# The last two layers of a recommendation tower: examples on partitions, and one VectorE operation for the scores

## The diff under test

Second layer: `h1` becomes the stationary operand and `w2s` the moving one, one matmul of 256 columns per chunk in place of two of 128; the examples then lie on partitions, for which ScalarE puts the bias `b2`, spread over all partitions, into the sums first. Third layer: one VectorE operation takes the maximum with 0, multiplies by `w3` (spread as well) and sums along the row into a column of `ycol`; each tile's column is stored by its own DMA. TensorE spreads `b2` and `w3` once, in pass 3, and ScalarE copies them out. The dense sums of the last tile are put into the banks by four ScalarE copies, ahead of the first layer's matmuls. The rest: two GpSimd memsets and one VectorE product change place or size, the last shuffle goes ahead of the last block of `top1`, and `top2(NT - 2, ...)` goes ahead of the last transposes.

```diff
+        rep = wl[:, 6, :]
+        ycol = sb("ycol", [P, NT])
...
-            sp.wait_ge(y_ready, NT)
-            sp.dma_start(out, yrow[:, :]).then_inc(stored, 16)
-            sp.wait_ge(stored, 16)
+            for t in range(NT):
+                sp.wait_ge(y_ready, t + 1)
+                sp.dma_start(out[:, t * TILE:(t + 1) * TILE].rearrange("o b -> b o"), ycol[:, t:t + 1]
+                             ).then_inc(stored, 16)
+            sp.wait_ge(stored, 16 * NT)
...
             pool.memset(zx[:, :], 0.0).then_inc(cleared, 1)
             pool.wait_ge(cleared, 1)
+            pool.memset(zx[96:97, :], 1.0).then_inc(cleared, 1)
+            pool.wait_ge(cleared, 2)
             pool.memset(mx[:, :, :], 0.0).then_inc(cleared, 1)
-            pool.wait_ge(cleared, 2)
-            pool.memset(tt[:, :, PR + 1], 1.0).then_inc(cleared, 1)
...
-                if u == 0:
-                    pool.memset(zx[96:97, :], 1.0).then_inc(cleared, 1)
...
-            def top1_dense():
-                ...
-                for o in range(KH):
-                    pe.matmul(h1_sums(t, o), pa("ident"), dsum[:, o, t * TILE:(t + 1) * TILE], start=True, stop=False,
-                              skip_group_check=True)
...
             def top2(t, c):
...
-                for o in range(H2 // P):
-                    mm = pe.matmul(h2_sums(t, o), w2s[:, c, o * P:(o + 1) * P], h1[:, c, :],
-                                   start=(c == 0 and (o == 0 or t == NT - 1)), stop=(c == KH - 1),
-                                   skip_group_check=True)
...
-            def top3(t):
-                pe.wait_ge(h2_ready, t + 1)
-                ...
+                mm = pe.matmul(h2_sums(), h1[:, c, :], w2s[:, c, :], start=False, stop=(c == KH - 1),
+                               skip_group_check=True)
+                if c == KH - 1:
+                    mm.then_inc(h2_done, 1)
+
+            def last_weights():
+
+                pe.wait_ge(setup_a, AS["wx"])
+                for i, (col, n) in enumerate((("b2", H2 // P), ("w3", H2 // P))):
+                    for o in range(n):
+                        mm = pe.matmul(ph[:, i * H2 + o * P:i * H2 + (o + 1) * P],
+                                       pb(col)[:, o:o + 1].broadcast_to([P, P]), pa("ident"),
+                                       start=(i == 0 and o == 0), stop=True, skip_group_check=True)
+                mm.then_inc(setup_pe, 1)
...
                 if i == NU:
                     top1(NT - 2, 2)
-                    top1(NT - 2, 3)
                 if 0 <= i - 1 < NU and not (inner and k == 2):
                     shuffle(i - 1)
+                if i == NU:
+                    top1(NT - 2, 3)
...
-                if 0 < t and k == 2:
-                    top3(t - 1)
...
-            top1_dense()
             top2(NT - 2, 0)
             top2(NT - 2, 1)
+            top2(NT - 2, 2)
+            top2(NT - 2, 3)
             z_transpose_last(0)
             z_transpose_last(1)
             z_transpose_last(2)
-            top2(NT - 2, 2)
-            top2(NT - 2, 3)
             top1_last(0)
             top1_last(1)
-            top3(NT - 2)
             top1_last(2)
...
-            top3(NT - 1)
...
-            def relu2(t):
-                act.wait_ge(h2_done, t + 1)
-                for o in range(H2 // P):
-                    last = act.activation(h2[:, o, :], ph[:, o * P:(o + 1) * P], ACT.Relu,
-                                          bias=pb("b2")[:, o:o + 1])
-                last.then_inc(h2_ready, 1)
+            def put_b2(t):
+                if t == 0:
+                    act.wait_ge(setup_a, AS["rep"])
+                else:
+                    act.wait_ge(y_ready, t)
+                act.activation(h2_sums(), rep[:, 0:H2], ACT.Copy).then_inc(b2_put, 1)
+
+            def put_dense(o):
+                t = NT - 1
+                ...
+                act.activation(h1_sums(t, o), dsum[:, o, t * TILE:(t + 1) * TILE], ACT.Copy).then_inc(dense_put, 1)
+
+            def rep_copy():
+                act.wait_ge(setup_pe, PES["rep"])
+                act.activation(rep[:, :], ph[:, :], ACT.Copy).then_inc(setup_a, 1)
...
-                if 0 < t and k == 2:
-                    relu2(t - 1)
+                    put_b2(t - 1)
...
+            def score(t):
+                if t == 0:
+                    dve.wait_ge(setup_a, AS["rep"])
+                dve.wait_ge(h2_done, t + 1)
+                if t:
+                    dve.wait_ge(y_ready, t)
+                dve.scalar_tensor_tensor(out=h2[:, :], in0=h2_sums(), scalar=0.0, in1=rep[:, H2:2 * H2],
+                                         op0=ALU.max, op1=ALU.mult, accum_out=ycol[:, t:t + 1]).then_inc(y_ready, 1)
...
+            def ones_column():
+                dve.memset(tt[:, :, PR + 1], 1.0).then_inc(ones_set, 1)
...
             def spread_wsi_rest():
-                done("sel", spread(range(CHUNKS[1][0], NCH)))
+                for c in range(CHUNKS[1][0], NCH):
+                    last = spread([c])
+                done("sel", last)
```

More of the change, by code:

```diff
@@ L174, in build @@
         oinv = sb("oinv", [P, 1])
-        yrow = wl[0:1, 6, :]
+        rep = wl[:, 6, :]
+        ycol = sb("ycol", [P, NT])
         zs = [dts[:, i, :].rearrange("p (g b) -> p g b", b=TILE) for i in range(2)]
@@ L179, in build @@
         h1 = wl[:, 2, :].rearrange("p (o b) -> p o b", b=TILE)
-        h2 = wl[:, 3, 0:H2].rearrange("p (o b) -> p o b", b=TILE)
+        h2 = wl[:, 3, 0:H2]
         zn = wl[:, 4, 0:USED]
@@ L195, in build @@
                               "ld_bs", "cleared"))
+        ones_set = sem("ones_set")
         ld_wl = [sem(f"ld_wl{h}") for h in range(2)]
@@ L216, in build @@
                              "zn_ready", "znt_done", "znt_ready"))
-        h1_done, h1_ready, h2_done, h2_ready, y_done, y_ready = (
-            sem(n) for n in ("h1_done", "h1_ready", "h2_done", "h2_ready", "y_done", "y_ready"))
+        h1_done, h1_ready, h2_done, y_ready = (
+            sem(n) for n in ("h1_done", "h1_ready", "h2_done", "y_ready"))
         stored = sem("stored")
         bias_put = sem("bias_put")
-        znt_part, h2_half = sem("znt_part"), sem("h2_half")
+        znt_part, dense_put, b2_put = sem("znt_part"), sem("dense_put"), sem("b2_put")
         def kof(u):
@@ L230, in h1_sums, with h2_sums @@
             if t == NT - 1:
-                return (pq[:, 0:P], pw[0][:, 0:P], pw[1][:, 0:P], pv[:, 0, 0:P])[o]
+                return (pq[:, 2 * P:3 * P], pw[0][:, 0:P], pw[1][:, 0:P], pv[:, 0, 0:P])[o]
             return ph[:, o * P:(o + 1) * P]
[L234 to L238, removed]
+        def h2_sums():
+            return ph[:, 0:H2]
         def zt_last(c):
@@ L262, in build @@
         PES = numbered(
-            "wsct", "g", "x", "g31", "bs", "xt", "xs", "wx")
+            "wsct", "g", "x", "g31", "bs", "xt", "xs", "wx", "rep")
         AS = numbered(
             "table", "wsce", "xstd", "xn", "xt", "xs", "xrows", "wx0", "wx",
-            "m0", "m1", "m2", "m3")
+            "m0", "m1", "m2", "m3", "rep")
         @block.sync
@@ L395, in gram @@
                     pe.wait_ge(setup_a, AS["xt"])
-                    pe.wait_ge(cleared, 3)
+                    pe.wait_ge(ones_set, 1)
                     pe.wait_ge(dense_ready, KH)
@@ L437, in flat_linear @@
                         pe.wait_ge(setup_a, AS["wx"])
-                        pe.wait_ge(cleared, 4)
+                        pe.wait_ge(cleared, 3)
                     pe.matmul(po[:, :], zx[:, t * TILE:(t + 1) * TILE], mw[:, g, :], start=False, stop=True
@@ L470, in top1 @@
                     mm = pe.matmul(h1_sums(t, o), w1s[:, c, o * P:(o + 1) * P], znt[:, c, :],
-                                   start=(c == 0), stop=(c == KD - 1), skip_group_check=True)
+                                   start=(c == 0 and o == 0), stop=(c == KD - 1), skip_group_check=True)
                 mm.then_inc(h1_done, 1)
@@ L476, in top1_last @@
                 t = NT - 1
+                if c == 0:
+                    pe.wait_ge(dense_put, KH)
                 if c < KD - 1:
@@ L489, in top2 @@
                 pe.wait_ge(h1_ready, t + 1 if t < NT - 1 else t + c + 1)
+                if c == 0:
+                    pe.wait_ge(b2_put, t + 1)
                 if t == 0 and c == 0:
                     pe.wait_ge(ld_w2, 16)
-                if t == NT - 1 and c == 0:
-                    pe.wait_ge(y_ready, t)
-                for o in range(H2 // P):
-                    mm = pe.matmul(h2_sums(t, o), w2s[:, c, o * P:(o + 1) * P], h1[:, c, :],
-                                   start=(c == 0 and (o == 0 or t == NT - 1)), stop=(c == KH - 1),
-                                   skip_group_check=True)
-                    if c == KH - 1 and (t == NT - 1 or o == H2 // P - 1):
-                        mm.then_inc(h2_done, 1)
-            def top3(t):
-                pe.wait_ge(h2_ready, t + 1)
[L503 to L508, removed]
```

(51 more changed lines are left out.)

## The program it belongs to

```python
e = stack([tbl_f[ids[:, f]] for f in range(26)])            # 512 x 26 x 64, gathered rows
y = layer_norm(einsum('bnd,ed->bne', e, Ws), gs, bs)        # e = 128
y = layer_norm(einsum('bne,pn->bep', y, Wsi), gsi, bsi)     # p = 32
x = layer_norm(dense @ Wd.T, gd, bd)
T = concat([x, y^T])                                        # 33 x 128 per example
Zflat = (T @ T^T)[lower triangle]                           # 528
z = (layer_norm(Zflat @ Wl.T, gl, bl) * mask)[:, :384]      # the other columns are 0
h = concat([z, dense])
h1 = maximum(h @ W_top1 + b_top1, 0)                        # 512 columns
h2 = maximum(h1 @ W_top2 + b_top2, 0)                       # 256 columns
out = h2 @ W_top3                                           # 1 column
```

## The kernel as it stood

| | before |
|---|---|
| median of 3 runs | 176.89 us (175.94 to 177.00) |
| the profiled execution: time, span | 175.74 us, 173.6 us |
| TensorE matmul busy (PE) | 149.1 us, 86% |
| VectorE busy (DVE) | 110.7 us, 64% |
| ScalarE busy (ACT) | 86.6 us, 50% |
| GpSimd busy (POOL) | 103.5 us, 60% |
| gathers (L330), 104 of them | 100.2 us busy, mean 964 ns |
| mean granted TensorE clock | 0.97 |
| chain that ended last: POOL, PE, issue, DMA | 54%, 21%, 18%, 3% |

### One profiled run, no edit

The page is one execution under the profiler, slowest core; times in us unless marked ns, Lnnn a source line. Parts: engine busy times, 40 slices in busy tenths (PEclk is TensorE's granted clock), DMA queues, the critical chain, the costliest instruction groups (busy, mean ns, idle before and its releaser), DMA issues.

```text
span 173.6 us, 5283 instructions
## 1 busy us (share of the span) xinstructions
PE 149.1 (86%) x2181; PEld 101.7 (59%) x2181; DVE 110.7 (64%) x255; ACT 86.6 (50%) x220; POOL 103.5 (60%) x112
## 2 busy tenths in 40 slices
PE   0398999988866889996799999979998998899995
PEld 0293545455545556645668757666965656484693
DVE  0763593998477878659287947777887459641511
ACT  2103855045786576545436747546647456822231
POOL 6778777777777777777777777777777300000000
PEclk9999999999975999999789999999999999999999
DMA  5947667484321345111111112111121100000000
GB/s 158 312 154 226 178 198 182 112 179 107 84 45 27 83 103 189 40 26 30 26 30 28 30 26 35 23 32 25 26 30 26 23 4 4 0 4 6 0 0 0
DMA packets 6965, 12.21 MB, mean 70 GB/s; under 512 B 2445, under 2 KB 2701, under 8 KB 6718
## 3 DMA queue, kind: packets, MB, share of 16 engines
q1 hardware_dynamic: 3470, 8.41, 16.3%
q0 software_dynamic: 3328, 3.41, 10.5%
q10 hardware_dynamic: 144, 0.05, 0.1%
HBM read 11.87 MB, written 0.00 MB: 68 GB/s over the span
## 4 chain that ended last, share of the span: by engine, by line
POOL 54%; PE 21%; issue 18%; DMA 3%; ACT 2%; DVE 1%; POOLq 1%; ACTq 0%; DVEq 0%
POOL emb L330 53%; PE po L433 4%; PE pv L388 2%; PE ph L495 2%; PE ph L470 2%; PE pg L405 2%; DMA emb<-table,idx 1%; PE pw L377 1%; DMA first<-starts 1%; PE po L439 1%; PE pg L420 1%; PE ph L506 1%; PE pq L357 1%; PE pw L482 1%; POOLq L91 1%
## 5 line engine op out<-in xcount | busy, mean ns | idle before, releaser
L330 POOL DMA_INDIRECT emb<-table,idx x104 | 100.2, 964 | 32.2 <-issue 31.2
L938 DVE TENSOR_REDUCE vary<-sq 128x16 f32<-128x512 f32 x32 | 20.4, 678 | 9.7 <-ACT sq L696 9.4
L377 PE MATMUL pw<-sel,emb 128*128 128x192 f32 (+4 forms) x128 | 21.6, 312 | 1.4 <-DVE emb L930 1.3
L357 PE MATMUL pq<-g,embt 128*128 128x128 f32 x104 | 17.0, 308 | 5.8 <-ACT embt L679 5.7
L696 ACT ACTIVATE sq<-pv 128x512 f32<-128x512 f32 x32 | 17.3, 592 | 9.4 <-PE pv L388 9.3
L918 DVE TENSOR_TENSOR prod<-pq,emb 128x384 f32<-128x384 f32 (+1 forms) x16 | 9.5, 591 | 18.9 <-PE pq L357 18.9
L377 PEld LDWEIGHTS pw<-sel,emb 128*128 128x128 f32 x128 | 19.1, 190 | 4.0 <-DVE emb L930 2.9
L948 DVE TENSOR_TENSOR tt<-pv,invy 128x512 f32<-128x512 f32 x32 | 20.6, 687 | 0.6
L388 PE MATMUL pv<-wt,wvf 64*128 64x512 f32 x64 | 20.9, 686 | 0.0
L357 PEld LDWEIGHTS pq<-g,embt 128*128 128x128 f32 x104 | 14.7, 212 | 9.5 <-ACT embt L679 7.5
L405 PEld LDWEIGHTS pg<-tt 128*32 128x32 f32 x1024 | 11.2, 109 | 13.1 <-issue 12.7
(11 more groups left out here) (148 smaller groups left out, 204.3 us busy)
## 6 DMA issues: line engine op xcount, KB each, us to landing
wl<-wlt SPq DMA_DIRECT2D x8, 256.0 KB, 3.0
emb<-table,idx POOLq DMA_INDIRECT x104, 2.5
mw<-wlt SPq DMA_DIRECT2D x4, 256.0 KB
wb<-wlt SPq DMA_DIRECT2D x3, 256.0 KB, 3.6
w1s<-w SPq DMA_DIRECT2D x3, 256.0 KB, 2.7
b_sb<-pack_b SPq DMA_DIRECT2D x1, 648.5 KB, 7.4
dts<-denset SPq DMA_DIRECT2D x1, 512.0 KB, 6.1
w1s<-w SPq DMA_DIRECT2D x1, 512.0 KB, 8.0
```

The source lines that it names most:

```text
L330: pool.indirect_dma_start(emb[:, k, :], None, table, bass.IndirectOffsetOnAxis(ap=idx[:, k:k + 1], axis=0)).then_inc(gathered[u], 16)
L357: mm = pe.matmul(pq[:, c * P:(c + 1) * P], embt[u % 2][:, c * P:(c + 1) * P], g2[:, :], start=True, stop=True)
L377: mm = pe.matmul(pw[(t * UPT + mm_) % 2][:, (lo - UR * mm_) * PR:(hi - UR * mm_) * PR], lhs, sel[:, c, lo - b0:hi - b0, :].rearrange("p j ...
L938: dve.tensor_reduce(vary[u % 2][:, s * UR:(s + 1) * UR], sq[:, s, :].rearrange("p (b q) -> p b q", q=PR), AX.X, ALU.add).then_inc(vary_rea ...
```

## Timing with the edit

Run time went up by 3.9%.

| | before | after |
|---|---|---|
| median | 176.41 us (175.25 to 177.00, 4 runs) | 183.76 us (182.04 to 185.64, 4 runs) |
| ratio after to before, 95% interval | | 1.0392 (1.029 to 1.0495) |
| profiled execution: time, span | 175.74 us, 173.6 us | 185.64 us, 183.8 us |

Forecast was 173.7 us; the kernel became 3.9% slower. The profiled execution of the changed kernel is its slowest of four (the ratio leaves it out), so its rows show where time went, and the sizes are taken from the timed runs further down.

A forecast was written before the change was run, and what follows sets the result against it. Gathers were taken to set the start of the final stretch, TensorE nearly all after it. Terms 0.5 + 1.0 + 0.3 + 0.7 + 0.5 + 0.9 - 0.7 = 3.2 us took 176.9 to 173.7 us, range 171.8 to 175.9.

The forecast's parts named there:

- The last store: End of the kernel: storing 128 separate 4-byte values instead of one row was guessed to add 0.7 us.
- Gathers: Before the final stretch: without the memset and long product, last gathers come 1.0 us forward, of which 0.5 counted.
- Third layer in the loop: At 147.78: TensorE's 0.99 wait for ReLUs and 0.60 of small matmuls go; 1.0 of 1.59 us counted.
- The end: Last tile: shuffle moved 0.3, earlier second layer 0.7, third layer 0.5, one VectorE operation 0.9 us saved.
- way to end slower: Scattered store 3 us dearer, VectorE's extra operations cancel the middle's gain: 177.9 us; slower by over 1% given 0.07.

## Review

### Why the prediction was wrong

The main cause of the loss is the way in which the scores leave the chip. The changed kernel has one example per partition, and stores each tile's 128 scores as 128 separate values of 4 bytes. With the same scores turned into rows by one small TensorE transpose and one copy, and stored as four rows of 512 bytes, the changed kernel took 172.75 us where the one before took 176.23. With single values kept for the first three tiles it took 179.36 us, 6.6 more; with only the last tile stored, as single values, 177.82 us, 5.1 more. Together 172.75 + 6.6 + 5.1 = 184.4 us, against 183.76 measured for the change. In what follows, "with rows alone" means the changed kernel with no store of single values.

- **The last store, priced at 0.7 us more than the row: mis-sized.** With the last tile's store alone it took 7.6 us from its issue to the end of the span, where the row took 1.62, so the term of 0.7 should have been 6.0. The timed price is 5.1 us, beside a kernel that also pays 0.65 for the transpose and copy. The prediction had no row of such a store and called its number a guess. The nearest rows, two loads of 52 KB (416 bytes per partition), landed 2.1 and 2.3 us after their issue; they say nothing about a store of 4-byte values. One store of all 512 values took 8.4 us in its single execution, so the price is nearly fixed.
- **The three earlier stores, for which the sum had no term: missing, and the largest part.** The prediction gave no reason for leaving them out. Placeholder rows of 512 contiguous bytes stored at the same three moments cost nothing, 172.36 us, so it is not a store in the middle that costs but one of single values.
  - Tile 0: with single values for this tile alone the kernel took 174.20 us, 1.45 more than with rows alone. The store goes out at 122 to 123 us among the last gathers, and the gather on the chain lands 4.3 to 4.8 us after its start instead of 2.4 to 2.5.
  - Tiles 1 and 2: with the first three tiles' single values the kernel took 179.36 us, 5.2 more again (4.9 by the ratios, as the two ran on different chips). The profiled executions, 5.0 us apart in span, show where. ScalarE stops for 3.8 us near 153 us, waiting for no engine of the program, and goes on 7.4 us after tile 1's store was issued (149.60 and 157.03; in the changed kernel 7.0, 151.99 and 158.96), which is about as long as such a store takes. Behind it TensorE waits 2.64 us, and then needs 4.28 us for what took 2.84, at a granted clock of down to 0.50 (157.53 to 161.81, against 154.62 to 157.46). Everything had begun 0.26 later already. Tile 2's store is issued only at 169.86, so none of this is its doing. It adds the last 0.65: the span ends 2.24 us after the row was issued instead of 1.59, which is 7.2 us after tile 2's store. In the changed kernel that part hides behind the last store, which is the 0.6 by which the sum above is too high.
  - The granted clock follows these waits. In the changed kernel's own profiled execution it also falls to 0.50 after TensorE has waited 1.81 us for the late gather; with rows alone it is 1.00 throughout from 118 us on.
- **What ScalarE waits for** is likely its next instructions, and that is argued, not shown. In the run with three stores of single values no instruction load appears from 150 to 158 us, and loads appear at 158 and 160; with rows alone, loads stand at 152 to 154 and 156 to 158. The Trainium skill, "Runtime: NRT & Kernel Launch", section "Instruction fetch mechanics", says that a sequencer drives a DMA queue of its own to fetch the next page while it runs the current one. The instruction queues' packets in the trace agree that such loads happen beside the work; no run here shows that ScalarE's wait ends with one.
- **Gathers, 1.0 us forward and 0.5 counted, for a memset taken from between two gathers and a VectorE product split into nine pieces: about right, and uneven.** The memset left its gap. The product in nine pieces took 2.50 us beside gathers of 1.33 and 1.04, against 1.95 beside gathers of 1.05 and 1.57, so the split saved only 0.25 us of gather time. The final stretch, from the quadratic form of the unit whose rows land near 130 us, starts at 131.64 before, at 131.01 with only the last tile's store and at 131.21 with placeholder rows, 0.4 to 0.6 forward. With rows alone it starts at 131.98, 0.34 later, though the last gather is issued at 134.14 instead of 135.42: there TensorE did not wait for a gather.
- **Third layer in the loop, 1.0 us: too high.** The expansion that waited for the third layer comes 16.15 us behind the start of the stretch instead of 16.74: 0.6. TensorE now waits 1.06 for ScalarE's bias copies, which the small matmuls had hidden.
- **The end, 0.3 for the shuffle's new place, 0.7 and 0.5 for the earlier tile's second and third layer out of the way, 0.9 for the one operation in place of the third layer: about right in every term.** With rows alone, against before: from the expansion to the last statistics 12.96 instead of 13.41, 0.45. From these to the last tile's first layer (164.00, before 165.43) 2.91 instead of 3.64, 0.7. From there to the end of the second layer (168.70, before 170.62) 4.70 instead of 5.19, 0.5. From there to the store, in the kernel that stores only its last tile, 0.46 instead of 1.36, 0.9.

The rows of the chain of waits behind these two, before and then with rows alone (start us, us, what):

```profile
131.64 0.94 PE pq L357 x6
...
148.38 1.53 PE pv L388 x3
...
161.79 0.71 DVE ost L962
```

```profile
131.98 0.94 PE pq L357 x6
...
148.13 1.55 PE pv L388 x3
...
161.09 0.71 DVE ost L965
```

Apart from its store term the prediction's sum was 3.9 us. The kernel with rows is 3.5 faster than before and pays 0.65 for transpose and copy, 4.1; with the placeholder rows it is 4.4. So the compute side was forecast well as a sum, in part because the loop's 0.4 too much and the end's 0.2 too little offset each other. The prediction's way to end slower, a store 3 us dearer and a middle in which VectorE's added work eats the gain, reached 177.9 us. The store was dearer than that, and what the middle lost it lost to the earlier stores and not to VectorE: with rows the gain is there. The transfer, priced by a guess, decided the sign.

The Trainium skill, "DMA: Bandwidth & Descriptors", section "Rules for kernel authors", says that a strided last dimension lowers to one descriptor per element and advises to rearrange so that it is contiguous. Here the last dimension of the store is a single element, and this case agrees with the count: each store of 128 values is 144 packets on SyncE's queue, where the row of 512 scores was 2. Turning them into rows was worth 11 us.

The Trainium skill, "DMA: Bandwidth & Descriptors", section "Anatomy of one DMA — SWDGE (gpsimd) path", gives a fixed cost of "~2.0 µs" for a DMA issued by GpSimd. The undisturbed gathers, which GpSimd issues, come near it with 2.4 to 2.5 us. The stores here are SyncE's, and the 7.6 us measured for one of single values show that such a figure cannot be carried over to it.

### What to carry to other kernels

When a change turns the layout so that a result lies one value per partition, look at how it is stored before anything else: 128 contiguous floats from one partition or 128 single ones differ by 5 to 6 us at the end of a kernel. A transpose and a copy, 0.65 us here, buy it back. A store that nobody waits for is not free either: here gathers in flight beside it landed 2 us late, and ScalarE stood still for 3.8 us without any semaphore of the program saying why. Where the sum rests on a transfer of a shape that no row shows, give it a wide range or call it the open term, whatever the other terms are worth.

### What the runs showed of the hardware

- A store to HBM of 128 values of 4 bytes, contiguous in HBM and one from each partition, took 7.5 to 7.6 us from issue to the end of the span; 512 values 8.4; one row of 2 KB, or four rows of 512 bytes, 1.6.
- Its packets are soon over (busy share 0.08 of the second from 177 us in the changed kernel, then 0.00 until the span ends at 183.8); most of the time lies behind them.
- Amid gathers the DMA engines' share is 0.85 in 124 to 126 us against 0.19 with rows in their place, but the store's 144 packets are only 0.039 of it. The gathers' own packets are the rest, 29 of them for 81.2% of the engines' time against 63 for 15.5%: an estimate from these shares is 0.9 us a packet instead of 0.08. In the changed kernel it is 73.3% for 41 gather packets in the same stretch, when the store's packets are already over.
- Why the landing comes so late, whether through the 4-byte size or through many engines writing into the same few hundred bytes, was not tried and stays open; so does why the gathers' packets take longer, and what ScalarE waits for.
